# A slot-attention and feed-forward block on eight cores: GpSimd's splits get later starting points, and the transposed softmax weights are split from PSUM

**Trace summary.** How to read it: one execution, slowest core, us unless ns; L and a number is a source line. 1 busy time by engine, 2 the same in 40 slices (tenths; PEclk the granted TensorE clock), 3 DMA queues, 4 the chain that set the end, 5 groups by cost and what they waited for, 6 DMA issues and landing times.

```text
span 660.0 us, 8354 instructions; the slowest of 8 cores (652.5 to 660.0 us)
## 1 busy us (share of the span) xinstructions
PE 628.8 (95%) x3236; PEld 519.8 (79%) x3236; DVE 421.0 (64%) x634; ACT 257.9 (39%) x428; POOL 263.0 (40%) x173
## 2 busy tenths in 40 slices
PE   7879999998999999999999999999989899999996
PEld 4658678786788877888788887888867888888885
DVE  4778989888864767367783677836689651232335
ACT  5344543343622542435424354243534241333211
POOL 2845644334500432354623546235442643444200
PEclk8888998999989999999999999999998889899999
DMA  8523433230250112102131021311112433330001
GB/s 232 194 102 122 120 134 96 96 95 33 64 192 1 64 65 65 37 29 63 35 96 34 31 60 37 96 32 33 58 41 65 129 95 97 95 96 32 1 1 64
DMA packets 22135, 50.02 MB, mean 76 GB/s; under 512 B 1744, under 2 KB 10064, under 8 KB 21456
## 3 DMA queue, kind: packets, MB, share of 16 engines
q1 hardware_dynamic: 13264, 41.10, 20.3%
q10 hardware_dynamic: 8832, 8.39, 4.0%
HBM read 44.24 MB, written 5.24 MB: 75 GB/s over the span
## 4 chain that ended last, share of the span: by engine, by line
PE 68%; DVE 19%; issue 5%; ACT 5%; DMA 3%; SPq 0%; DVEq 0%
PE bank L56 11%; PE bank L58 10%; PE bank L57 10%; DVE proj L748 6%; PE bank L1237 3%; PE bk_ov L1274 2%; PE bk_ok L1392 2%; PE bk_ab L56 2%; PE bank L1242 2%; PE bk_ab L57 2%; PE bk_ab L58 2%; DVE part_lo L781 2%; ACT part_hi L565 1%; DMA proj<-w2t 1%; PE bk_u L58 1%
## 5 line engine op out<-in xcount | busy, mean ns | idle before, releaser
L477 POOL TENSOR_TENSOR pack_lo<-stage,pack_hi 128x1024 fp32r<-128x1024 f32 (+1 forms) x67 | 163.2, 2452 | 207.5 <-ACT pack_hi L528 207.4
L528 ACT ACTIVATE pack_hi<-stage 128x1024 fp32r<-128x1024 f32 x68 | 68.7, 1044 | 11.0 <-PE bk_ov L58 8.3
L748 DVE TENSOR_TENSOR proj<-proj 128x1024 f32<-128x1024 f32 x32 | 63.2, 1977 | 3.7 <-DMA proj<-w2t 3.7
L56 PE MATMUL bank<-pack_hi,x_hi 128*128 128x512 f32 x124 | 52.5, 424 | 0.0
L58 PE MATMUL bank<-pack_hi,x_lo 128*128 128x512 f32 x124 | 48.9, 394 | 0.0
L56 PE MATMUL bank<-x_hi,pack_hi 128*128 128x512 f32 x120 | 48.8, 407 | 0.0
L57 PE MATMUL bank<-pack_lo,x_hi 128*128 128x512 f32 x124 | 48.6, 392 | 0.0
L57 PE MATMUL bank<-x_lo,pack_hi 128*128 128x512 f32 x120 | 48.4, 403 | 0.0
L58 PE MATMUL bank<-x_hi,pack_lo 128*128 128x512 f32 x120 | 48.3, 403 | 0.0
L56 PE MATMUL bank<-ws_hi,pack_hi 128*128 128x512 f32 x88 | 35.1, 399 | 0.5 <-POOL pack_lo L477 0.5
L58 PE MATMUL bank<-ws_hi,pack_lo 128*128 128x512 f32 x88 | 34.8, 396 | 0.0
(11 more groups left out here) (308 smaller groups left out, 1710.2 us busy)
## 6 DMA issues: line engine op xcount, KB each, us to landing
stage<-w SPq DMA_DIRECT2D x16, 512.0 KB, 4.2
stage<-wkv SPq DMA_DIRECT2D x12, 512.0 KB, 3.8
stage<-x_pre SPq DMA_DIRECT2D x11, 512.0 KB, 3.6
proj<-w2t ACTq DMA_DIRECT2D x4, 1024.0 KB, 6.0
w2f<-rows ACTq DMA_DIRECT2D x4, 1024.0 KB, 5.7
stage<-wg SPq DMA_DIRECT2D x8, 512.0 KB, 3.4
stage<-wo SPq DMA_DIRECT2D x8, 512.0 KB, 4.0
stage<-w2f SPq DMA_DIRECT2D x8, 512.0 KB, 4.1
```

Of the source, the lines that this page charges most:

```text
L56: pe.matmul(out, a_hi, b_hi, start=(start and n == 0), stop=False)
L477: pool.tensor_tensor(lo[:, at], stage_of(name)[0][:, at], hi[:, at], ALU.subtract).then_inc(pack_ready, 1)
L528: act.activation(parts(name)[0][:, span(name)], raw[:, span(name)], ACT.Copy).then_inc(pack_hi_ready, 1)
L748: dve.tensor_tensor(dst[:, :, e], src[:, :, 0], src[:, :, 1], ALU.subtract if e else ALU.add)\
```

**Timings so far.**

- time, median of 3 runs: 656.36 us (656.23 to 666.15)
- time of the profiled execution: 661.84 us
- its span, slowest core (all cores: 652.5 to 660.0): 660.0 us
- TensorE (PE) busy: 628.8 us, 95%
- VectorE (DVE) busy: 421.0 us, 64%
- GpSimd (POOL) busy: 263.0 us, 40%
- ScalarE (ACT) busy: 257.9 us, 39%
- chain that ended last, by engine: PE 68%, DVE 19%, issue 5%, ACT 5%, DMA 3%

**Computes.**

```python
z = jax.lax.cumlogsumexp(s, axis=2)                  # s = clip(x @ Ws)
g = exp(concat([z[:, :, :1], z[:, :, :-1]], 2) - z)
p = exp(s - z)
hk = hk * g_t[:, :, None, :] + k_t[..., None] * p_t[:, :, None, :]
ok = einsum('bhk,bhkm->bhm', q_t, hk)                # for every token t
pv = softmax(okT, axis=-1)
hv = hv * g_t[..., None] + p_t[..., None] * v_t[:, :, None, :]
ov = einsum('bhm,bhmv->bhv', pv_t, hv)
o = o * rsqrt(mean(square(o), -1) + EPS) * g_norm_weight * (gate * sigmoid(gate))
x = _layernorm(x + o @ Wo)
x = _layernorm(x + fwht(silu(x @ W1.T) * (x @ W3.T)) @ W2.T)
```

**Patch.** In each step GpSimd waits for the softmax product of that step (`pv_ready`) before it splits `e_tok`, `v_tok`, `hv` and the packs of that place. In the last step the packs also wait for the first normed rows, and the last packs of all (from `W3`, 1 on) wait for the last roots of the first layer norm. The high part and the rest of `pvT` are both taken from the PSUM bank of the transpose and no longer from its copy in SBUF; TensorE waits for the rest (`pvT_lo_ready`) before it overwrites that bank.

```diff
                 if 1 <= n <= POOL_ROOTS:
                     factor_by_power(n - 1)
+
+                pool.wait_ge(pv_ready, n + 1)
                 if n >= SPLIT_FROM:
                     operands = [(ek_lo, e_tok, ek_hi), (v_lo, v_tok[:, :, :], v_hi)] if c < NC - 1 else []
                     for k, (lo, whole, hi) in enumerate(operands + [(hv_lo, hv[:, :, :], hv_hi)]):
                         pool.wait_ge(step_hi_ready, (split_count(n - 1) if n > SPLIT_FROM else 0) + k + 1)
                         pool.tensor_tensor(lo, whole, hi, ALU.subtract).then_inc(step_lo_ready, 1)
+                if n == LAST:
+                    pool.wait_ge(normed, 1)
                 split_low(*IN_STEP.get(n, []))
+            pool.wait_ge(ln_step, ROOT_STEPS)
             split_low(*PACKS[PACK_AT[AT_TAIL[0]]:])
...
                 if n >= SPLIT_FROM:
-                    act.wait_ge(pvT_ready, n + 1)
-                    act.activation(pvT_hi, pvT[:, :, :], ACT.Copy).then_inc(pvT_hi_ready, 1)
+                    act.activation(pvT_hi, bk_ok[:, 256:512].rearrange("p (a t) -> p a t", a=PAIRS), ACT.Copy)\
+                        .then_inc(pvT_hi_ready, 1)
...
                     dve.wait_ge(pvT_hi_ready, n - SPLIT_FROM + 1)
-                    dve.tensor_tensor(pvT_lo, pvT[:, :, :], pvT_hi, ALU.subtract).then_inc(pvT_lo_ready, 1)
+                    dve.tensor_tensor(pvT_lo, bk_ok[:, 256:512].rearrange("p (a t) -> p a t", a=PAIRS), pvT_hi,
+                                      ALU.subtract).then_inc(pvT_lo_ready, 1)
...
                     pe.wait_ge(pvT_ready, NC * g)
+                    if g > 1:
+                        pe.wait_ge(pvT_lo_ready, NC * g - SPLIT_FROM)
...
                 if n:
                     pe.wait_ge(pvT_ready, n)
+                if n > SPLIT_FROM:
+                    pe.wait_ge(pvT_lo_ready, n - SPLIT_FROM)
```

**Outcome.** Faster: a run takes 1.0% less time than it did.

The changed kernel takes 649.38 us (median of 20 runs) against 656.07 us before (20 runs); the ratio is 0.9896, 95% interval 0.9888 to 0.9903. It is 1.0% faster, about 6.7 us. The forecast was 651.3 us, with a range of 647 to 656.5.

The account below looks back on a forecast made before the run. TensorE, busy 95% of the span, was taken as the bound, so only its waits could be won: 2.8, 2.0 and 1.2 us make 6.0, taken as 5 because some return elsewhere; forecast 651.3 us, range 647 to 656.5.

Parts of the forecast that it names:

- the wait behind the split of the weights: In three steps, TensorE's wait for the values behind VectorE's split of pvT, 2.8 us, should go.
- the 2.0 us wait for the softmax product in the last step: TensorE's wait for pv there should go, since about 2.2 us of stretch on roots and softmax vanish.
- 1.2 of the 2.1 us wait for the normed rows: Only 1.2 us counted as won: three held packs start with the last two norm instructions; one pack can stretch them.
- most other stretched instructions pay nothing: Most other stretched VectorE instructions end before TensorE needs them, so they were given no gain.
- the held splits would still be in time for the values: Held GpSimd splits need about 3.5 us after pv; values came some 5 us after pv in the steps read.
- the sum of 5 us: TensorE's waits to be won make 6.0 us; some return as waits elsewhere, so 5 is taken.
- The way to the other side: Held splits end too late, about 0.5 us in each of 11 steps, both norms wait out a pack: about 658 us.

**Why the prediction was near the time, and which of its steps failed.**

The main cause of the gain: VectorE instructions whose tensor operands all lay in SBUF (reductions and row statistics excepted) were held for as long as a GpSimd split was running, and in a few steps TensorE waited for what they made. In three steps the split of the transposed softmax weights took 2.2 us under a pack split (GpSimd's split of a pack of weights) and 0.42 us once it read PSUM, with the pack split still running over it. With that read alone, GpSimd's starts left as before, the kernel took 652.98 us against 656.22 (ratio 0.9951); with the source back in SBUF and the pack split started behind it instead, 653.01 us. So it is the overlap that costs, and either way out of it is worth the same. GpSimd's later starts alone, with the weights split from SBUF, took 653.33 us (ratio 0.9957); they win mostly in other steps, so that the two halves add.

The Trainium skill, "SBUF — State Buffer", section "Who interferes with whom", says: "A DVE instruction with two SBUF inputs contends with a GpSimd instruction that reads SBUF". The page's "Summary: rules for kernel authors" adds that the second one to issue waits until the first has ended. The trace agrees that they contend: 2.20 us with two inputs in SBUF, 0.42 us with one of them in PSUM. Which of two waits cannot be read from the starts in the records: of the two norm instructions the first starts at 505.87 us, the pack at 505.91, and it was the norm that was held. The section "Who interferes with whom" also counts `tensor_scalar` among what can contend and says that a `tensor_reduce` on trn2 never does. The trace agrees with the first in the two norm instructions (2.56 and 2.73 us under the packs, 0.54 without), and with the second in the row maximum of the softmax, a `TENSOR_REDUCE` on SBUF, which before the change took its 0.42 us under a pack split of the last step.

Step by step:

- That the wait behind the split of the weights, 2.8 us in three steps, would go: right, a little too small. The three steps became shorter by 3.56 us, 1.2 each for a listed wait of 0.9; TensorE's idle time in such a step fell from 1.02 to 0.10 us, and 0.27 us of matmul time went with it.
- That the 2.0 us wait for the softmax product in the last step would be won: this step failed in part. The wait went, and the step ahead of it gave 0.98 us, since the roots were no longer stretched. But the packs that now start later fell on a small instruction with both operands in SBUF, which took 2.09 us for 128x4 numbers (0.16 before), and the values in the last step then waited 1.6 us. That is not the fault of the packs' extra wait for the first normed row: without both late waits the instruction took 1.87 us and the values waited 1.4.
- That 1.2 of the 2.1 us wait for the normed rows would be won: this step failed. The wait went from 2.3 to 2.7 us in all. The packs were released at the very moment at which the two norm instructions start, and each of those took over 2.5 us, not one of them at most. With the last packs held until all four rows were normed, the norms took 1.00 us, the wait was 0.2 us and the kernel 647.09 us (ratio 0.9859). With both late waits of the change left out it took 649.16 us (0.9894): as the change has them, they are worth nothing.
- That most other stretched instructions pay nothing: this step failed, in the good direction. In the last step of the first head group the softmax subtraction took 2.10 us before and 0.43 after, and that step became 1.20 us shorter; the last steps of the next two groups gave 0.3 us each. Together this is 1.8 us that the sum left out. The 0.42 us that the prediction set against the subtraction's 1.65 is its shortest time in the 16 steps; its median was 0.81 and its longest 2.10, so this stretch stood in the trace of before.
- That the held splits would still be in time for the values: right. After the change no wait of TensorE in the steps ends on one of them.

So the sum of 5 us lay near the 6.7 us measured in part by luck: the two terms of the last step and the tail (the softmax wait and the rows, 3.2 us together) gave 1.5 us, 0.98 in the step ahead and 0.48 in the tail, and what they missed was made good by the 1.8 us of three steps that were not counted and by a first term that was 0.8 us larger. The way to the other side that was named needed late splits, which did not come; its second half, both norm instructions held by the packs, is what happened, and it cost the tail's gain.

In the step that was not counted, VectorE before and after (one line each):

```profile
240.04 2.10 DVE L969 TENSOR_TENSOR sm<-sm,row_max 128x256 f32<-128x256 f32 x1
```

```profile
240.77 0.43 DVE L974 TENSOR_TENSOR sm<-sm,row_max 128x256 f32<-128x256 f32 x1
```

and GpSimd in the kernel before, whose pack ends at 241.86 us, 0.28 us ahead of the held subtraction:

```profile
239.46 2.40 POOL L477 TENSOR_TENSOR pack_lo<-stage,pack_hi 128x1024 fp32r<-128x1024 f32 x1 [1.19 <-ACT pack_hi L528]
```

The list of TensorE's waits would have shown it: on that stretch it names 0.7 us for the gate and 0.4 us for the copy of the weights, both behind the held subtraction, in rows that the prediction left out; neither names the softmax. After the change both waits are gone from that stretch.

**What to carry to other kernels.**

Compare the longest and the median time of the same VectorE instruction: where they differ by up to a GpSimd instruction's length, look at what runs on GpSimd over it and where the operands lie. Giving one operand from PSUM cost nothing here, where the value was still there, and it helped with GpSimd's work left where it was; moving GpSimd's work paid only where no instruction that TensorE waits for came under it instead, for the next one in line took the stretch (holding the last packs for the roots won nothing here, holding them for the normed rows 2.3 us more, and even then the split of the first feed-forward product took 2.81 us in place of 0.69, and TensorE waited 1.7 us for it). No run here tried packs released behind that split too, or behind the small instruction of the last step. Then check the TensorE waits near the ones that you mean to remove, since the held instruction need not be the one named.

**What was not expected of the hardware.**

- The size of the VectorE instruction did not set what it lost: root instructions on 128x2 numbers took 1.70 and 2.33 us under a pack split, 0.17 us without, and one on 128x4 took 2.09 us. What was paid is the rest of GpSimd's instruction.
- An instruction that reads a single tensor in SBUF is not always free of it: the norms and the first two instructions of the last roots (all `TENSOR_SCALAR`) were held, while the row statistics (`BATCH_NORM_STATS2`) took their 0.69 us under a running split.
- A wait of TensorE cost more than its length where the clock fell behind it: in the tail of the changed kernel, after 4 us with 1.75 us of work, the granted clock was 0.86 in the next 2 us, 0.50 (1.2 GHz) in the 2 behind them and 0.78 in the 2 after that. With the last packs held for the normed rows, which removed the 2.7 us of waits there, all but 0.2, the stretch was 3.9 us shorter; 2.3 us of it stayed in the whole kernel.
